# Half of the softmax maxima added by VectorE, half as a bias of ScalarE's exponentials, and k transposed ahead of the weights

### Which function is being tuned?

```python
def local_attention(q, k, v):          # w = WINDOW = 32
    ...
    bk2, bv2 = (look(bk), look(bv))    # a window and the one before it: 64 keys
    ...
    sim = jnp.einsum('bhwie,bhwje->bhwij', bq, bk2) * QK_SCALE
    sim = jnp.where(mask, -jnp.finfo(sim.dtype).max, sim)
    attn = jax.nn.softmax(sim, -1)
    out = jnp.einsum('bhwij,bhwje->bhwie', attn, bv2)
    return out.reshape(b, h, n, d)
...
for i in range(DEPTH):                 # 6
    x = attn_layer(shift_tokens(x), Wqkv[i], q_scale[i], k_scale[i], Wo[i]) + x
    x = ffn_layer(shift_tokens(x), ln_g[i], ln_b[i], W1[i], b1[i], W2[i], b2[i]) + x
```

### Which lines change?

The transpose of the maxima, its copy and the matmuls that add them go, with their constant. For the 8 heads of the first bank VectorE adds the negated maxima to the scores and writes them to `pw` in SBUF, where one exponential works in place. For the 8 heads of the second bank ScalarE runs one exponential for each head, with the negated maximum as its bias; each also gives its row sums (`accum_out`), so that VectorE sums only the first half. In the orders of TensorE and ScalarE the first two transposes of tile t+1 (k) now come ahead of those of tile t's weights, and the first projection of v comes behind the weights, ahead of the hidden layer.

```diff
         turns, use = [], {}
         for t in range(FIRST_PERIOD, PERIODS):
-            if is_tile(t):
-                turns.append(("max", t))
             if is_tile(t - 2):
                 turns += [("on", t - 2, 0), ("on", t - 2, 1)]
             if job(t, 5) is not None:
                 turns.append(("out", job(t, 5)))
+            if is_tile(t + 1):
+                turns += [("qk", t + 1, 0), ("qk", t + 1, 1)]
             if is_tile(t):
                 turns += [("pt", t, 0), ("pt", t, 1)]
-            if is_tile(t + 1):
-                turns += [("qk", t + 1, 0), ("qk", t + 1, 1)]
...
-                def turn_max(n):
-                    emptied(pe, ("max", n))
-                    pe.wait_ge(max_done, 2 * n + 2)
-                    nc.tensor.transpose(bank(("max", n))[:, 0:128], nmx[:, :], ident[:, :]).then_inc(turn_done, 1)
-
-                def shift(n):
-
-                    pe.wait_ge(mt_ready, n + 1)
-                    if n == 0:
-                        pe.wait_ge(pick_ready, 1)
-                    for e in range(2):
-                        last = nc.tensor.matmul(PS[e], mt[:, :],
-                                                pick[:, e, :].unsqueeze(2).broadcast_to([32, PAIRS, 2 * WIN]), start=False, stop=True,
-                                                skip_group_check=True)
-                    last.then_inc(shift_done, 1)
...
                     if is_tile(t + 2):
                         project(t + 2, 0)
                         project(t + 2, 1)
-                    if is_tile(t):
-                        turn_max(t)
                     if is_tile(t - 2):
                         turn_result(t - 2, 0)
                         turn_result(t - 2, 1)
-                    if is_tile(t):
-                        shift(t)
                     if is_tile(t + 2):
                         project(t + 2, 2)
                         project(t + 2, 3)
...
                         mlp_output(job(t, 5))
                     if is_tile(t - 1):
                         weigh(t - 1)
+                    if is_tile(t + 1):
+                        turn_qk(t + 1, 0)
+                        turn_qk(t + 1, 1)
                     if is_tile(t):
                         weights_across(t, 0)
                         weights_across(t, 1)
                     if is_tile(t + 1):
-                        turn_qk(t + 1, 0)
-                        turn_qk(t + 1, 1)
+                        project_v(t + 1, 0)
                     if job(t, 4) is not None:
                         hidden(job(t, 4), 0)
                     if is_tile(t + 1):
-                        project_v(t + 1, 0)
                         turn_qk(t + 1, 2)
                         turn_qk(t + 1, 3)
...
                 def maximum(n):
                     dve.wait_ge(score_done, n + 1)
-                    if n:
-                        dve.wait_ge(turn_done, use[("max", n - 1)] + 1)
                     for e in range(2):
                         nc.vector.tensor_reduce(nmx[:, e * PAIRS:(e + 1) * PAIRS],
                                                 PS[e].rearrange("p (h j) -> p h j", j=2 * WIN),
                                                 AX.X, ALU.max, negate=True).then_inc(max_done, 1)
 
+                def shift(n):
+
+
+                    dve.wait_ge(max_done, 2 * n + 1)
+                    if n:
+                        dve.wait_ge(turn_done, use[("pt", n - 1, 0)] + 1)
+                        dve.wait_ge(rsum_done, n)
+                    nc.vector.tensor_tensor(pw[:, 0, :, :], PS[0].rearrange("p (h j) -> p h j", j=2 * WIN),
+                                            nmx[:, 0:PAIRS].unsqueeze(2).broadcast_to([128, PAIRS, 2 * WIN]),
+                                            ALU.add).then_inc(shift_done, 1)
+
                 def sum_weights(n):
                     dve.wait_ge(exp_done, n + 1)
-                    nc.vector.tensor_reduce(rs[:, :, :], pw[:, :, :, :], AX.X, ALU.add).then_inc(rsum_done, 1)
+                    nc.vector.tensor_reduce(rs[:, 0, :], pw[:, 0, :, :], AX.X, ALU.add).then_inc(rsum_done, 1)
                     dve.wait_ge(rsum_done, n + 1)
                     nc.vector.reciprocal(rr[:, :, :], rs[:, :, :]).then_inc(rr_ready, 1)
...
                 dve.wait_ge(zeroed, 2)
                 for t in range(FIRST_PERIOD, PERIODS):
                     if is_tile(t):
                         maximum(t)
+                        shift(t)
...
-                def copy_max(n):
-                    act.wait_ge(turn_done, use[("max", n)] + 1)
-                    if n:
-                        act.wait_ge(shift_done, n)
-                    nc.scalar.activation(mt[:, :], bank(("max", n))[0:32, 0:TILE], ACT.Copy).then_inc(mt_ready, 1)
-
                 def exponentials(n):
                     act.wait_ge(shift_done, n + 1)
                     if n:
                         act.wait_ge(turn_done, use[("pt", n - 1, 1)] + 1)
-                        act.wait_ge(rsum_done, n)
-                    nc.scalar.activation(pw[:, :, :, :].rearrange("p e h j -> p (e h j)"), ps[:, 0:2 * CH],
-                                         ACT.Exp).then_inc(exp_done, 1)
+                        act.wait_ge(rr_ready, n)
+                    nc.scalar.activation(pw[:, 0, :, :], pw[:, 0, :, :], ACT.Exp)
+                    act.wait_ge(max_done, 2 * n + 2)
+                    for h in range(PAIRS):
+                        last = nc.scalar.activation(pw[:, 1, h, :], PS[1][:, h * 2 * WIN:(h + 1) * 2 * WIN], ACT.Exp,
+                                                    bias=nmx[:, PAIRS + h:PAIRS + h + 1],
+                                                    accum_out=rs[:, 1, h:h + 1])
+                    last.then_inc(exp_done, 1)
...
                         square(t + 2, 0)
                         square(t + 2, 1)
-                    if is_tile(t):
-                        copy_max(t)
                     if is_tile(t - 2):
                         copy_result(t - 2, 0)
                         copy_result(t - 2, 1)
...
                     if is_tile(t + 2):
                         square(t + 2, 2)
                         square(t + 2, 3)
-                    if is_tile(t):
-                        copy_weights(t, 0)
-                        copy_weights(t, 1)
                     if job(t, 4) is not None:
                         affine(job(t, 4))
                     if is_tile(t + 1):
                         copy_qk(t + 1, 0)
                         copy_qk(t + 1, 1)
+                    if is_tile(t):
+                        copy_weights(t, 0)
+                        copy_weights(t, 1)
+                    if is_tile(t + 1):
+                        copy_v(t + 1, 0)
                     if job(t, 4) is not None:
                         gelu(job(t, 4), 0)
                     if is_tile(t + 1):
-                        copy_v(t + 1, 0)
                         copy_qk(t + 1, 2)
                         copy_qk(t + 1, 3)
...
```

More of the change, by code:

```diff
@@ L1103, in transformer_stage @@
         mask = sb("mask", [128, 2, CH], BF16)
-        pick = sb("pick", [32, 2, PAIRS], F32R)
         xs = sb("xs", [128, L])
@@ L1117, in transformer_stage @@
         kt = sb("kt", [128, PAIRS, WIN + L])
-        nmx = sb("nmx", [128, 128])
-        mt = sb("mt", [32, TILE], F32R)
+        nmx = sb("nmx", [128, 2 * PAIRS])
         pw = sb("pw", [128, 2, PAIRS, 2 * WIN])
@@ L1137, in transformer_stage @@
         zeroed = sem("tr_zeroed")
-        pick_ready = sem("tr_pick_ready")
         wo_loaded = sem("tr_wo_loaded")
@@ L1162, in transformer_stage @@
         max_done = sem("tr_max_done")
-        mt_ready = sem("tr_mt_ready")
         shift_done = sem("tr_shift_done")
@@ L1193, in transformer_stage @@
         MLP_LOADS = 16 * 6
-        CONST_LOADS = 16 * 4
+        CONST_LOADS = 16 * 3
         def is_tile(n):
@@ L1254, in emptied @@
                 pe.wait_ge(hid_ready, HT * m + i + 1)
-            elif what == "max":
-                pe.wait_ge(mt_ready, m + 1)
             elif what == "pt":
@@ L1343, in _ @@
                 sp.dma_start(mask[:, :, :], w["c_mask"]).then_inc(const_loaded, 16)
-                sp.dma_start(hb[0:32, 0, 0:2 * PAIRS], w["c_pick"]).then_inc(const_loaded, 16)
                 load_mlp(0)
@@ L1753, in _ @@
                 nc.vector.memset(xs[64:128, 0:1], 0.0)
-                nc.vector.memset(xf[64:128, 0:1], 0.0)
-                nc.vector.memset(nmx[:, :], 0.0).then_inc(zeroed, 1)
+                nc.vector.memset(xf[64:128, 0:1], 0.0).then_inc(zeroed, 1)
                 dve.wait_ge(zeroed, 2)
@@ L1906, in _ @@
                 act.wait_ge(zeroed, 2)
-                nc.scalar.activation(pick[:, :, :].rearrange("p e h -> p (e h)"), hb[0:32, 0, 0:2 * PAIRS],
-                                     ACT.Copy).then_inc(pick_ready, 1)
                 nc.scalar.preload_act_table_set("natural_log_exp_and_others")
@@ L2318, in constants @@
     t["c_mask"] = np.ascontiguousarray(np.tile(m, (1, 1, PAIRS))).astype(bf)
```

### What did one profiled run look like?

How to read it: one execution, slowest core, us unless ns; L and a number is a source line. 1 busy time by engine, 2 the same in 40 slices (tenths; PEclk the granted TensorE clock), 3 DMA queues, 4 the chain that set the end, 5 groups by cost and what they waited for, 6 DMA issues and landing times. The chain is left out here.

```text
span 4451.3 us, 161745 instructions
## 1 busy us (share of the span) xinstructions
PE 3982.7 (89%) x69962; PEld 2703.1 (61%) x70154; DVE 3161.9 (71%) x4790; ACT 2691.3 (60%) x4870; POOL 2434.7 (55%) x2168
## 2 busy tenths in 40 slices
PE   7789999999999999999999999999999994588887
PEld 5567666666766676666667666766666662122223
DVE  5577777777777777777777777777777765477755
ACT  5456666666666666666666666666666653266655
POOL 3476566666666666666666666666665651211105
PEclk9899999999999999999999999999999997599978
DMA  1123222232223322223222232322222220211100
GB/s 45 35 72 82 65 64 65 70 90 67 68 61 77 79 74 65 64 70 84 70 67 69 66 87 62 76 60 73 68 66 65 66 70 29 36 30 25 27 9 24
DMA packets 163974, 271.58 MB, mean 61 GB/s; under 512 B 40260, under 2 KB 49476, under 8 KB 162244
## 3 DMA queue, kind: packets, MB, share of 16 engines
q1 hardware_dynamic: 163272, 261.26, 23.8%
HBM read 23.84 MB, written 4.19 MB: 6 GB/s over the span
## 5 line engine op out<-in xcount | busy, mean ns | idle before, releaser
L1390 POOL TENSOR_TENSOR tr_qm<-tr_qm,tr_qn 128x1024 f32<-128x1024 f32 x384 | 910.6, 2378 | 377.8 <-DVE tr_qn L1677 375.8
L1800 ACT ACTIVATE tr_sqr<-ps 128x512 f32<-128x512 f32 x768 | 458.1, 597 | 603.2 <-PE ps L1455 570.5
L1384 POOL TENSOR_TENSOR tr_qm<-tr_qm,tr_rn 128x1024 f32<-128x1024 f32 x384 | 723.4, 1906 | 15.1
L1455 PE MATMUL ps<-tr_whi,tr_xhi 128*128 128x512 f32 x1152 | 559.9, 486 | 27.6 <-POOL tr_xlo L1399 14.6
L1674 DVE TENSOR_TENSOR tr_qm<-ps,tr_rope 128x512 f32<-128x512 f32 x768 | 524.3, 683 | 40.0 <-ACT tr_sqr L1800 33.7
L1677 DVE TENSOR_TENSOR tr_qn<-ps,tr_rope 128x512 f32<-128x512 f32 x768 | 522.0, 680 | 0.0
L1558 PE MATMUL ps<-ident,tr_qm 128*128 128x128 f32 x3072 | 432.5, 281 | 56.1 <-ACT tr_pt L1826 47.9
L1694 DVE TENSOR_REDUCE tr_nmx<-ps 128x8 f32<-128x512 f32 x384 | 247.4, 686 | 325.7 <-PE ps L1497 325.7
L1826 ACT ACTIVATE tr_pt<-ps 128x512 f32<-128x512 f32 x384 | 209.4, 595 | 428.8 <-PE ps L1525 428.8
L1685 DVE TENSOR_REDUCE tr_ss<-tr_sqr 128x16 f32<-128x1024 f32 x384 | 463.6, 1207 | 0.0
L1455 PE MATMUL ps<-tr_wlo,tr_xhi 128*128 128x512 f32 x1152 | 459.6, 399 | 0.3 <-issue 0.3
(11 more groups left out here) (242 smaller groups left out, 8162.2 us busy)
## 6 DMA issues: line engine op xcount, KB each, us to landing
tr_v<-tr_tv SPq DMA_DIRECT2D x1152, 128.0 KB
tr_v<-tr_tv SPq DMA_DIRECT2D x672, 64.0 KB
tr_wraw<-in_tr_wqkv SPq DMA_DIRECT2D x6, 1536.0 KB
tr_xs<-xa SPq DMA_DIRECT2D x48, 128.0 KB, 2.5
tr_xf<-xa SPq DMA_DIRECT2D x48, 128.0 KB, 2.3
tr_xs<-xa SPq DMA_DIRECT2D x48, 127.8 KB, 3.0
tr_xf<-xa SPq DMA_DIRECT2D x48, 127.8 KB, 2.3
sm_qs<-sm_hi SPq DMA_DIRECT2D x64, 64.0 KB
```

Of the source, the lines that this page charges most:

```text
L1384: nc.gpsimd.tensor_tensor(x, x, rn[:, n % 2, i, :].unsqueeze(2).broadcast_to([128, HEADS, DH]), ALU.mult).then_inc(scaled, 1)
L1390: nc.gpsimd.tensor_tensor(x, x, qn[:, 2 * i:2 * i + 2, :], ALU.add).then_inc(add_done, 1)
L1455: last = nc.tensor.matmul(out, x[:, par, tokens], wt[:, col:col + CH], start=(k == 0), stop=(k == 2))
L1800: nc.scalar.activation(sqr[:, i, :], PK[i % 2], ACT.Square).then_inc(sq_done, 1)
```

### What were the times without the change?

| | |
|---|---|
| time, median of 3 runs | 4449.71 us (4449.33 to 4450.36) |
| profiled execution: its time | 4453.36 us |
| profiled execution: span | 4451.3 us |
| TensorE busy (matmul) | 3982.7 us, 89% |
| VectorE busy | 3161.9 us, 71% |
| ScalarE busy | 2691.3 us, 60% |
| GpSimd busy | 2434.7 us, 55% |
| granted TensorE clock, 1000 to 3000 us | 1.00 |
| busy from 1000 to 3000 us: TensorE, VectorE, ScalarE, GpSimd | 1889.9, 1498.3, 1260.6, 1266.0 us |

### What happened to the run time?

The kernel now needs 2.3% more time.

The changed kernel takes 4547.41 us (median of 4 runs, 4544.38 to 4563.54) against 4449.52 us before: a ratio of 1.023, 95% interval 1.0205 to 1.0256, or 98 us more. The profiled execution took 4563.54 us with a span of 4561.5 us. It is the slowest of the four, 16 us above their median, so its waits are somewhat longer than usual.

A forecast was written before the change was run, and what follows sets the result against it. The prediction took TensorE as nearly always busy, with ScalarE's exponentials deciding how long it waits. To 4450 us it added 160 (150 for ScalarE, 10 for GELU), giving 4610 us, range 4370 to 4800.

The forecast's parts named there:

- VectorE gives much of it back: After the scores, a 0.68 us addition delays both rotations and the fourth projection; weighing starts no earlier, 0.3 us later in this tile.
- The gain on the other side: On TensorE, dropping the maxima's additions and transpose and moving a 0.25 us wait saves at best about 0.9 us a tile.
- ScalarE decides: Exponentials take 3.3 to 5.1 us instead of 1.03, so TensorE waits 0.6 to 2.4 us a tile, likeliest 0.8, 150 us.
- the 6.3 us that the prediction allowed: Results' copies end some 3.6 us after the scores, leaving about 2.7 us for ScalarE's exponentials before TensorE waits.
- GELU no longer covered: In 48 hidden-layer tiles a projection of v no longer covers GELU and its table load; 0.2 us net each, 10 us.

### Why was the prediction right on slower and wrong on the reason that weighs most?

**The outcome.** Forecast were 4610 us, 4370 to 4800, and slower with a chance of 0.65. Measured were 4547 us, a ratio of 1.023 (1.0205 to 1.0256): the direction held, and the loss was 98 us instead of 160. In part that is luck. Of the forecast 160 us, 150 were ScalarE's, and these hardly came; two losses for which the sum had no term, VectorE's addition and TensorE's waits for its own instructions, gave back 1.1 and 0.7 points of the 2.3 when each was taken out alone.

**The main cause.** The largest single part of the loss is VectorE's addition. TensorE's saving was not to be had, because VectorE stood right behind it, and the change put more work on VectorE at that very place. After the scores TensorE can start its fourth projection only when VectorE has taken the maxima and made two rotations. Before, that projection began 4.50 us after the scores, on average; with VectorE's 0.68 us addition between maxima and rotations it began at 4.53 us, although TensorE had 0.6 us less work a tile (17.0 to 16.4 us), and a wait of 1.1 us a tile for the rotations stood there instead. With that addition alone taken out the projection began at 4.19 us and the ratio fell from 1.023 to 1.0124 (1.0079 to 1.0168), with the pauses for instructions, told of below, down by 8 us of 2000 as well. Put alone into the kernel before, the addition gave 1.0149 (1.0132 to 1.0166), though that edit also lengthened TensorE's program by an instruction a tile and its pauses for instructions grew from 33 to 46 us of 2000. With TensorE's part removed, nothing in its place and its program kept at the old length, the kernel was faster by only 0.2% (ratio 0.998, 0.9966 to 0.9993). That is the most that the removal was seen to be worth; the addition cost several times as much.

**VectorE gives much of it back: right, but not in the sum.** The prediction put the addition in the chain from maxima to second rotation and expected the weighing to start no earlier, and 0.3 us later in its tile. In the median of the tiles without work for the MLP it began 5.23 us after the scores before and 5.45 us after: later by 0.2 us. The fourth projection itself hardly moved. The prediction took its start before as 1522.8, where the trace has 1522.92, and it expected the rotations to end 4.6 us after the maxima began, where they took 4.3 us (1507.35 to 1511.62), because these instructions overlap by some 0.1 us: they last 0.68 us each and start 0.60 us apart. None of this delay stands in the sum of 160 us. The gain on the other side was put at 0.9 us a tile at best; TensorE's work fell by 0.6 us, and a wait of 0.1 us for the copied maxima went as well.

**ScalarE decides: wrong, the step that failed.** It was given 0.8 us a tile, 150 us of the 160. Two estimates were too high. The exponentials of a tile took 3.0 us, below the estimate of 3.3 to 5.1: each accumulator is read by an instruction of 245 ns behind one of 351 ns, but a pair starts every 0.29 us, since they overlap, and lengths were added where steps count. And with the copy of the maxima and TensorE's matmuls gone, they started 3.1 us after the scores, rather than 3.6. So they ended 6.1 us after the scores, ahead of the 6.3 us that the prediction allowed. With one exponential of 128x512 in place of the eight small ones only the tiles with a hidden layer went faster at the weights' transposes (from 1.63 to 1.34 us behind k's, the 1.34 that the other tiles had all along), and the ratio fell only from 1.023 to 1.0193 (1.0176 to 1.021): 0.4 points, some 16 us and hardly clear of the noise.

**GELU no longer covered: right, too small.** The prediction gave 0.2 us net for each of the 48 tiles with a hidden layer, 10 us. The wait for GELU measured 0.97 us in place of one of 0.6 us, and with the order of before put back the ratio was 1.0188 (1.0171 to 1.0205), some 19 us less.

**What it lacked: TensorE waits for its own instructions.** The removal took seven instructions a tile out of TensorE's program of about 143,000 instructions, which shifted the runs of small matmuls against the 16 KB blocks in which it is fetched, and pauses at the borders of these blocks rose from 33 to 51 us of 2000. Behind six of them the granted clock also fell to 1.2 GHz, in the kernel before behind one. With seven instructions of idle waits added to the changed kernel, so that the runs lay as before, the pauses were 38 us, the clock fell behind two of them, and the ratio was 1.0159 (1.013 to 1.0187): 0.7 points, about 31 us, with no other work changed. The removal alone, without a replacement, made the kernel slower by 0.7% (1.0054 to 1.0087), and the same kernel with the seven instructions was 0.2% faster.

**The parts together.** Taken out one at a time, the addition gave back 1.1 points, the place in the fetched blocks 0.7, the order 0.4 and the small exponentials 0.4: 2.6 for a loss of 2.3. They were not taken out together, so how they overlap is open.

### What carries over to other kernels?

Before work is moved off the busiest engine, look for the engine that stands next behind it at the same place: here, with TensorE's part gone and nothing in its place, the projection that needs VectorE's rotations came only 0.3 us earlier (4.19 instead of 4.50 us after the scores), so little could be won, and work moved into that chain cost more than the saving was worth. In this unrolled program seven idle instructions a tile moved the time by 0.7 to 0.9% through the fetch of instructions; before a difference of that size is put down to the work, compare at equal program length.

### What did the runs show of the hardware?

TensorE pauses for want of instructions, mostly inside dense runs of small matmuls: up to 2.5 us at a time, each of the 283 pauses of 0.9 us and more at the same place in a count of 256 instructions, 1.1 to 1.6 us after a fetch of 16 KB had ended. How often it happens depends on where the runs lie in the blocks (67 against 39 us of 2000 for the same work). Behind some of these pauses the granted clock was 0.5, that is 1.2 GHz (behind six in 2000 us of the changed kernel, behind two with its runs shifted back). On ScalarE an exponential of 128x64 with bias and row sums is two instructions of 351 and 245 ns that overlap with the next pair, a step of 0.29 us. Without the loads of v the scores' run of 128 small matmuls took 1.52 us instead of 1.65.
